# Last layer: the shared FFN computed in fp32 beside the routing, and token rows scattered into and out of expert slots

## The edit

Shared FFN: its weights are loaded whole, long before, and its gate and up products (12 units of a 128-row block and half of the tokens) run in plain fp32 on TensorE between the counting products and the first tile; the down products of five of the eight blocks of 128 tokens follow, each with the transposed residual, and the other three come after the tile loop. The high and low parts of the input are no longer made for this layer.

Rows: each token row gets a tail of eight words that carries the return index, four times the token plus the choice. When the slots are known, 32 indirect stores scatter the rows into `xs` in memory, which ScalarE's queue has filled early in the program with zeros and an index out of bounds. The tile loop loads pairs of row tiles from `xs` with plain loads, in a ring of eight, and scatters each tile's result by its own index to `y_out`; rows with the index out of bounds are dropped. The one-hot matrices and their product are gone. At the end, eight plain loads bring the four results of each token back.

```diff
+XW = C + 8
+NOTOK = K3 * N
+RING = 8
+ORING = 4
+EARLY = 5
+XTILES = MAXTILES + MAXTILES % 2
+UNITS = 2 * CH3
...
+        y_ext = arena[:, 0:2 * TT * XW].rearrange("p (b k c) -> p b k c", b=2, c=XW)
+        shw_at, ring_w = 6 * LN, KC * 2 * I1 + 2 * C
+        shw = arena[:, shw_at:shw_at + CH3 * 3 * C].rearrange("p (j n) -> p j n", n=3 * C)
+        ring_at = ([2 * TT * XW + n * ring_w for n in range(RING - 2)]
+                   + [shw_at + CH3 * 3 * C + n * ring_w for n in range(2)])
+        w13 = [arena[:, at:at + KC * 2 * I1] for at in ring_at]
+        w2 = [arena[0:IH, at + KC * 2 * I1:at + ring_w] for at in ring_at]
...
+        xg = scanbuf[:, 0:RING * XW].rearrange("p (r c) -> p r c", c=XW)
+        yk = arena[:, 0:TT * K3 * C].rearrange("p (k c n) -> p k c n", c=K3, n=C)
...
+        sh_bank = [(ps_w[:, :], ps_m[:, :])] + [(quarter(ps_acc, c, 0), quarter(ps_acc, c, 1)) for c in range(KC)]
+        down_bank = [quarter(ps_acc, c, h) for c in range(KC) for h in range(2)]
...
-            load_chunks(f3, t["w_sh"], 3 * C, range(2))
-
...
+            sp.wait_ge(y_ready, 12)
+            sp.dma_start(shw[:, :, :], t["w_sh"].rearrange("(j p) n -> p j n", p=P)).then_inc(shw_in, 16)
...
+            def load_weights(j, r):
 
                 e = sp.value_load(te_row[0:1, bass.ds(j, 1)], min_val=0, max_val=E3 - 1)
                 if not (isinstance(j, int) and j < RING):
                     sp.wait_ge(o_ps, j - (RING - 1))
-                sp.dma_start(w13[r], t["w13"][bass.ds(e * P, P), :]).then_inc(w13_tile[r], 16)
-                sp.dma_start(w2[r], t["w2"][bass.ds(e * IH, IH), :]).then_inc(w2_tile[r], 16)
+                sp.dma_start(w13[r], t["w13"][bass.ds(e * P, P), :]).then_inc(w_tile[r], 16)
+                sp.dma_start(w2[r], t["w2"][bass.ds(e * IH, IH), :]).then_inc(w_tile[r], 16)
+
+            def load_x(j, r, lap):
+
+                if not (isinstance(j, int) and j < RING):
+                    for n in (r, r + 1):
+                        sp.wait_ge(o_sent[n % ORING], 16 * (RING // ORING * lap + n // ORING) - 16)
+                sp.dma_start(xg[:, r:r + 2, :], xs[bass.ds(j * P, 2 * P), :].rearrange("(r p) c -> p r c", p=P)
+                             ).then_inc(x_pair[r // 2], 16)
 
             for j in range(RING):
-                load_tile(j, j)
+                load_weights(j, j)
+            for b in range(2):
+                sp.wait_ge(xs_sent[b], 16 * TT * K3 // 2)
+            for j in range(0, RING - 2, 2):
+                load_x(j, j, 0)
+            for j in range(RING, 2 * RING):
+                load_weights(j, j % RING)
+                if j % 2 == 0:
+                    load_x(j - 2, (j - 2) % RING, (j - 2) // RING)
...
+            for n in range(ORING):
+                sp.wait_ge(o_sent[n], 16 * len(range(n, MAXTILES, ORING)))
+            back = y_out.rearrange("(k p q) c -> p k (q c)", p=P, q=K3)
+            for k in range(TT):
+                sp.dma_start(yk[:, k, :, :].rearrange("p q c -> p (q c)"), back[:, k, :]).then_inc(yk_in[k], 16)
...
+            def sh_unit(q):
+
+                j, h = divmod(q, 2)
+                if q == 0:
+                    pe.wait_ge(shw_in, 16)
+                    pe.wait_ge(lg_read, 1)
+                elif q == 1:
+                    pe.wait_ge(yt_sb, 2 * TT // 2)
+                elif q >= 3:
+                    pe.wait_ge(sh_h, q - 2)
+                for ps, off in zip(sh_bank[q % 3], (0, C)):
+                    for k in range(KC):
+                        last = mm(ps, shw[:, j, off + k * P:off + (k + 1) * P], quarter(yT, k, h),
+                                  start=(k == 0), stop=(k == KC - 1))
+                last.then_inc(sh_gu, 1)
+
+            def sh_token(k):
+
+                bank = down_bank[k % 4]
+                for c in range(KC):
+                    nc.tensor.transpose(bank[:, c * P:(c + 1) * P], xT[:, c, k * P:(k + 1) * P], ident[:, :])
+                for j in range(CH3):
+                    last = mm(bank[:, C:2 * C], hid3[:, j, k * P:(k + 1) * P], shw[:, j, 2 * C:3 * C],
+                              start=(j == 0), stop=(j == CH3 - 1))
+                last.then_inc(sh_down, 1)
+
+            sh_unit(0)
             for k in range(K3):
                 pe.wait_ge(rank_in, 3 + k)
                 for ps, kind in ((ps_g, 1), (ps_u, 2)):
                     last = mm(ps[:, 0:TT * E3], tri[:, kind, :], oh[:, k, :, :].rearrange("p t e -> p (t e)"),
                               start=(k == 0), stop=(k == K3 - 1))
             last.then_inc(rank_done, 1)
-            for k in range(K3 * TT):
-                if k % TT == 0:
...
+            for q in range(1, UNITS):
+                sh_unit(q)
+            pe.wait_ge(sh_h, UNITS)
+            for k in range(EARLY):
+                if k >= 4:
+                    pe.wait_ge(sh_base, k - 3)
+                sh_token(k)
+            pe.wait_ge(sh_base, EARLY)
...
-            gated(f3, 3, True, lambda j: E + CH1 + CH2, open_shared)
...
+            for k in range(EARLY, TT):
+                if k - EARLY >= 4:
+                    pe.wait_ge(sh_base, k - 3)
+                sh_token(k)
...
+            act.wait_ge(zrow_ready, 2)
+            group = XTILES // 4
+            for n in range(4):
+                act.dma_start(xs[n * group * P:(n + 1) * group * P, :].rearrange("(j p) c -> p j c", p=P),
+                              zrow.unsqueeze(1).broadcast_to([P, group, XW])).then_inc(xs_zero, 16)
...
-            act.wait_ge(f2.h_used, 2 * f2.n)
-            split_in(3, f3, 3 * C)
...
+            for b in range(2):
+                for k in range(TT // 2):
+                    act.wait_ge(yt_ps, k + 1)
+                    nc.scalar.copy(y_ext[:, b, 2 * k:2 * k + 2, 0:C],
+                                   ps_acc[:, k // 2, (k % 2) * HALF:(k % 2 + 1) * HALF]
+                                   .rearrange("p (k c) -> p k c", c=C)).then_inc(yt_sb, 1)
+            for q in range(UNITS):
+                act.wait_ge(sh_gu, q + 1)
+                if q >= 2:
+                    act.wait_ge(sh_h, q - 1)
+                fn(act_s[:, q % 2, :], sh_bank[q % 3][0], ACT.Silu).then_inc(sh_act, 1)
             softmax_exp(4, ex[:, :, :])
+            act.wait_ge(sh_h, UNITS)
+
+            def sh_residual(k):
+
+                act.wait_ge(sh_down, k + 1)
+                nc.scalar.copy(fin[:, k, :], down_bank[k % 4][:, 0:C]).then_inc(sh_x, 1)
+
+            for k in range(EARLY):
+                sh_residual(k)
...
+                    if not (static and j - 2 < ORING):
+                        act.wait_ge(o_sent[(r - 2) % ORING], 16 * (RING // ORING * lap + (r - 2) // ORING))
+                    nc.scalar.copy(o3[:, (r - 2) % ORING, :], o_bank[r % 2]).then_inc(o_sb, 1)
...
+            pool.wait_ge(lg_done, 4)
+            pool.wait_ge(tokidx_ready, K3)
+            pool.wait_ge(xs_zero, 16 * 4)
...
+                b = k % 2
+                if k >= 2:
+                    pool.wait_ge(xs_sent[b], 16 * TT)
+                nc.gpsimd.tensor_copy(y_ext[:, b, :, C].bitcast(I32), tokidx[:, k, :]).then_inc(idx_ready, 1)
+                if k < 2:
+                    pool.wait_ge(yt_sb, 4 * b + 4)
+                if k % 2 == 0:
+                    pool.wait_ge(slots_ready, k // 2 + 1)
+                own_wait(idx_ready, k + 1)
+                for n in range(TT):
+                    nc.gpsimd.indirect_dma_start(
+                        xs, bass.IndirectOffsetOnAxis(ap=slot_i[:, k * TT + n:k * TT + n + 1], axis=0),
+                        y_ext[:, b, n, :], None).then_inc(xs_sent[b], 16)
+
+            def scatter(j, r):
+                own_wait(o_sb, j + 1)
                 nc.gpsimd.indirect_dma_start(
...
+                    y_out, bass.IndirectOffsetOnAxis(ap=xg[:, r, C:C + 1].bitcast(I32), axis=0),
+                    o3[:, r % ORING, :], None, bounds_check=NOTOK - 1, oob_is_err=False
+                ).then_inc(o_sent[r % ORING], 16)
...
-            def gather_back(k):
-
...
...
+            def sh_mult(q):
+
+                j, h = divmod(q, 2)
+                dve.wait_ge(sh_act, q + 1)
+                v.tensor_tensor(hid3[:, j, h * HALF:(h + 1) * HALF], act_s[:, q % 2, :], sh_bank[q % 3][1],
+                                ALU.mult).then_inc(sh_h, 1)
+
+            def sh_add(k):
+
+                dve.wait_ge(sh_x, k + 1)
+                v.scalar_tensor_tensor(fin[:, k, :], down_bank[k % 4][:, C:2 * C], gates[:, k, 0:1], fin[:, k, :],
+                                       ALU.mult, ALU.add).then_inc(sh_base, 1)
...
+                link(v.tensor_tensor(slots4[:, 0:half], oh[:, k:k + half],
+                                     r2[:, :, :].unsqueeze(1).broadcast_to([P, half, TT, E3]), ALU.mult))
                 link(v.tensor_reduce(place_f[:, 0, k * TT:(k + half) * TT],
-                                     slots4[:, k:k + half].rearrange("p k t e -> p (k t) e"), AX.X, ALU.add))
```

(236 more changed lines are left out.)

35 lines of the change are left out of this document (6 added, 29 removed).

## The computation

```python
def _L3_ffn_ref(hidden_states, gate_w, shared_gate_w, w13, w2, se_gate_up_w, se_down_w):
    ...
    x = hidden_states.reshape(-1, H)
    gu = x @ se_gate_up_w.T
    I_sh = se_down_w.shape[1]                      # 704
    shared = jax.nn.silu(gu[:, :I_sh]) * gu[:, I_sh:] @ se_down_w.T
    shared = shared * jax.nn.sigmoid(x @ shared_gate_w.T)
    probs = jax.nn.softmax((x @ gate_w.T).astype(jnp.float32), axis=-1)
    weights, sel = jax.lax.top_k(probs, TOP_K)     # 4 of 60
    cw = jnp.zeros((M, E), jnp.float32).at[jnp.arange(M)[:, None], sel].add(weights)
    def step(acc, ews):
        w13_e, w2_e, cw_e = ews
        gu_e = x @ w13_e.T
        h = jax.nn.silu(gu_e[:, :I]) * gu_e[:, I:]
        return (acc + cw_e[:, None] * (h @ w2_e.T), None)
    sparse, _ = jax.lax.scan(step, jnp.zeros((M, H), jnp.float32), (w13, w2, cw.T))
    return (shared + sparse).reshape(orig_shape)
...
x = x + _L3_ffn_ref(_L3_cond_ref(x, ...), L3_ffn_gate_w, ...)
```

## The kernel as it stood

| what | value |
|---|---|
| time, median of three | 758.31 us |
| span of the profiled execution | 757.0 us |
| busy: TensorE, VectorE, GpSimd, ScalarE | 591.7, 587.4, 368.3, 289.7 us |
| share of DMA engines, 40 slices | `7000001020101000000011549999999999973431` |
| granted TensorE clock, 40 slices, tenths | `9895799959999996999976579999999999999999` |
| bytes moved, mean rate | 95.01 MB, 126 GB/s |
| indirect gathers of token rows, GpSimd | 91, 1049 ns each |
| loads of weights per tile | 352 KB and 176 KB |
| stores of two tiles' results | 45 of 256 KB, 6.6 us to landing |
| sums of the slots, second half, VectorE | 414.09 us, 1.17 long |

### Its profile

The page is one execution under the profiler, slowest core; times in us unless marked ns, Lnnn a source line. Parts: engine busy times, 40 slices in busy tenths (PEclk is TensorE's granted clock), DMA queues, the critical chain, the costliest instruction groups (busy, mean ns, idle before and its releaser), DMA issues.

```text
span 757.0 us, 11556 instructions
## 1 busy us (share of the span) xinstructions
PE 591.7 (78%) x2680; PEld 445.5 (59%) x2680; DVE 587.4 (78%) x1044; ACT 289.7 (38%) x605; POOL 368.3 (49%) x455
## 2 busy tenths in 40 slices
PE   1764789959988986777771189999999999889976
PEld 0553333447666664555560178787788877777654
DVE  6999899967999965899969756667677666663777
ACT  6100400143222353433333056666666665653321
POOL 3420566245766503777604666454445444406880
PEclk9895799959999996999976579999999999999999
DMA  7000001020101000000011549999999999973431
GB/s 236 0 0 1 14 28 28 32 66 23 42 21 42 21 29 28 15 28 28 18 39 55 172 141 301 312 309 310 296 307 317 301 299 283 268 226 112 125 90 57
DMA packets 50290, 95.01 MB, mean 126 GB/s; under 512 B 7165, under 2 KB 21681, under 8 KB 50137
## 3 DMA queue, kind: packets, MB, share of 16 engines
q1 hardware_dynamic: 31977, 66.66, 27.7%
q0 software_dynamic: 5904, 16.13, 8.5%
q10 hardware_dynamic: 12384, 11.93, 4.7%
HBM read 80.67 MB, written 14.03 MB: 125 GB/s over the span
## 4 chain that ended last, share of the span: by engine, by line
PE 41%; DVE 33%; DMA 9%; issue 8%; ACT 4%; POOL 2%; DVEq 1%; SPq 1%; POOLq 0%; ACTq 0%
PE ps_acc L567 10%; DVE rden L1029 5%; PE ps_g L469 5%; PE ps_u L469 5%; PE ps_w L585 4%; PE ps_acc L460 4%; DMA ekvr<-in_w 4%; DVE db L1014 4%; DVE df L1014 3%; PE ps_m L585 3%; PE ps_acc L438 3%; DMA ek<-in_w 3%; DVE work L1172 2%; PE ps_m L373 2%; DMA euk<-in_w 2%
## 5 line engine op out<-in xcount | busy, mean ns | idle before, releaser
L904 POOL DMA_INDIRECT euk<-y_rows,tok_col x91 | 95.4, 1049 | 68.5 <-POOL tok_col L901 63.2
L460 PE MATMUL ps_acc<-hid,w_hi 128*128 128x512 f32 x216 | 74.2, 424 | 30.9 <-DVE hid L1176 29.7
L830 POOL TENSOR_TENSOR w_lo<-wring,w_hi 128x256 fp32r<-128x256 f32 (+1 forms) x54 | 52.6, 988 | 84.2 <-ACT w_hi L678 65.5
L711 ACT CAST hid<-work 128x512 fp32r<-128x512 f32 x54 | 33.5, 620 | 140.3 <-DVE work L1172 140.3
L567 PE MATMUL ps_acc<-hid,xg_hi 128*128 128x352 f32 x182 | 67.5, 371 | 20.2 <-DVE w_lo L1296 8.0
L460 PEld LDWEIGHTS ps_acc<-hid,w_hi 128*128 128x128 f32 x216 | 38.1, 189 | 46.4 <-DVE hid L1176 20.5
L567 PE MATMUL ps_acc<-hid 128*128 128x352 f32 x182 | 59.6, 328 | 0.0
L567 PE MATMUL ps_acc<-w_lo,xg_hi 128*128 128x352 f32 x182 | 59.5, 327 | 0.0
L438 PE MATMUL ps_acc<-work,wring 128*128 128x512 f32 x128 | 57.6, 594 | 0.0
L1029 DVE RECIPROCAL rden<-rden 128x256 f32<-128x256 f32 x32 | 55.7, 1741 | 0.3
L567 PEld LDWEIGHTS ps_acc<-hid,xg_hi 128*128 128x128 f32 x182 | 35.0, 192 | 32.5 <-DVE w_lo L1296 17.8
(11 more groups left out here) (252 smaller groups left out, 1622.7 us busy)
## 6 DMA issues: line engine op xcount, KB each, us to landing
o_rows<-o ACTq DMA_DIRECT2D x45, 256.0 KB, 6.6
euk<-in_w SPq DMA_DIRECT2D x30, 352.0 KB, 6.1
ek<-in_w SPq DMA_DIRECT2D x16, 352.0 KB, 5.9
ekv<-in_w SPq DMA_DIRECT2D x15, 352.0 KB, 6.1
ekvr<-in_w SPq DMA_DIRECT2D x15, 352.0 KB
kv<-in_w SPq DMA_DIRECT2D x15, 352.0 KB, 6.1
euk<-in_w SPq DMA_DIRECT2D x30, 176.0 KB
wring<-in_w_l SPq DMA_DIRECT2D x11, 384.0 KB, 3.0
```

The lines of the kernel that those rows point to most:

```text
L460: last = mm(quarter(ps_acc, c, h), w, x, start=first and n == 0, stop=last_one and n == 2)
L830: nc.gpsimd.tensor_tensor(w_lo[:, slot, cols], wring[:, slot, cols], w_hi[:, slot, cols].bitcast(F32), ALU.subtract).then_inc(f.w_lo, 1)
L904: nc.gpsimd.indirect_dma_start(xg[:, r, :], None, t["y_rows"], bass.IndirectOffsetOnAxis(ap=tok_col[:, r:r + 1], axis=0)).then_inc(x_tile[ ...
```

## Expected

It took TensorE's pace of 2.6 us a tile to bound the loop, with transfers hidden by eight slots. First gate product 470 + loop 237 + draining 4 + end 29 = 740 us, range 723 to 768.

## On the chip

Run time went up by 2.0%.

The changed kernel took 770.79 us (median of four, 767.77 to 771.42) against 757.09 us for the kernel before on the same chip: a ratio of 1.0196, 95% interval 1.0155 to 1.0237. It is slower, by about 2%.

What follows compares the result with a forecast made beforehand.

Steps and rivals of the forecast that it cites:

- three stages: Whole kernel: first gate product near 470 us, tile loop 237 us plus 4 draining, then about 29 us behind it.
- With eight slots I take 2.6 us a tile: Tile loop: with a ring of eight row slots each tile takes 2.6 us, 237 us in all; before, the average was 2.7.
- ten undisturbed tiles: Tile loop before the change: where nothing stalls, ten tiles take 25.9 us (481.0 to 506.9), 2.6 us each.
- 4 for draining: End of the tile loop: draining adds 4 us after the 237 us of tiles, so the loop ends near 711.
- The rival named in the prediction: Tile loop: row loads wait for scatters; at 4 to 5 us each, 3.0 us a tile, kernel 776 us; slower by over 0.5%: 0.21.
- 3.7 us for copy and issue: Tile loop, rival's circle: copy and issue take 3.7 us and must fit with scatter and load into four steps.
- The first gate product near 470: Ahead of the loop: nine shared units (32 us), five token blocks (14.5) and start-up (6) put it 30 us later than before.
- The 32 row scatters, put at 34 us: Ahead of the loop: priced like the earlier gathers at 1.05 us each, they end before the first gate product near 470.
- 29 us behind the loop instead of 72: After the loop: last scatter 3.5 us, 4 MB read back 19, last combine and store 6.

## Looking back

### Why the prediction was wrong

It forecast 740 us, faster than before, and the kernel took 770.79, slower by 2%. Two of its three stages came out near their forecast times, one of them partly by luck; the tile loop didn't, and it decides the sign.

**The main cause.** After the change each tile's return index lies in the tail of its token rows, and the indirect scatter reads it there. A slot for rows may be loaded again only when the scatter of the tile eight earlier has landed, and of these eight steps TensorE's order uses three (a tile's down product comes three tiles behind its transposes) and loading rows in pairs one more, so scatter, load, transposes, gate, down, copy and issue have to fit into four tiles. In the trace of the changed kernel one such turn runs from 531.45 to 544.14 us: scatter, from issue to the next load, 6.2; load of rows until their transposes start 2.9; transposes, gate and down 2.3; copy and issue 1.3; together 12.7 us. Over the loop it is 276.4 us / 91 = 3.04 us a tile, against 2.70 before. Copying the index into a tile of its own, so that a row slot no longer waits for the scatter, took the loop from 276.4 to 243 us and the kernel from 770.8 to 738.8; loading rows tile by tile, which keeps the wait but gives it five steps instead of four, took it to 743.4. Both are faster than before the change (0.977 and 0.9815 of it, both intervals below 1).

**"With eight slots I take 2.6 us a tile" is the step that failed.** It took the pace of ten undisturbed tiles before the change, and judged the ring by weights, which the deeper ring does hide (no wait for weights is left in the loop after), and by bytes, which did fall: the transfers carried 234 GB/s between 520 and 560 us after, where 302 had been carried before. But a row slot comes free only when a store has landed, and a turn of that ring is a sum of latencies. The loop was put at 237 us and 4 for draining, and took 276.4: 35 us more. The first product 4.5 us earlier and an end 1.4 us shorter than forecast bring that down to the 29.5 us by which the span of 769.5 exceeds 740. Nor is 2.6 what TensorE needs: with the index copied aside two gate products follow each other after 2.27 us (515.27, 517.54), and then a load of rows holds it up once in four tiles. That this averages 2.67, near the 2.6 taken, is luck.

**The rival named in the prediction was the right one.** It said that copy and issue (3.7 us), scatter and load must fit four steps, and that with 4 to 5 us for each transfer a tile takes 3.0 us and the kernel 776. Its 3.7 us for copy and issue came as 3.6, transposes and products of the turn counted in. It was written from the right rows, indirect transfers of 6.4 us in the loop before and 2.7 with little traffic, but then being slower was given a chance of about one in five. The circle added up to 11.7 to 13.7 us by its own terms, 2.9 to 3.4 us a tile, and four tiles at 2.6 are 10.4; the sum should have been made with the circle, not with TensorE's pace. The scatter took 5.1 us at the median, nearer to the loaded figure.

**The first gate product near 470** came at 465.5: units and token blocks in fp32 filled TensorE until 462. The 32 row scatters, put at 34 us and hidden behind that work, took 43.2, from 411.55 to 454.75, because 0.3 us and more stands between one issue and the next; they were hidden by a few us only. With the whole shared FFN moved behind the loop the first gate product still came at 458.75, because the 32 row scatters landed at 454 and the first load of rows followed. So of the 26 us that routing grew, 19 would be there without any shared FFN, and it adds 7. What it would cost without the scatters wasn't run.

**29 us behind the loop instead of 72** came as 27.6 instead of 71.9. The gain comes with moving the shared FFN: before, its products fill the chain from the last down product at 685.14 to 744.94, and with the fp32 work behind the loop the kernel took 821.8 us, 51 us more than with it beside the routing. But the sum came right partly by luck. It had 3.5 us for the last scatter, 19 for reading 4 MB back, and 6 for the last combine and store. The chain after doesn't hold the reads at all: they start at 745.33, 3.5 us after the last down product as forecast, and run beside the work that sets the time: the three token blocks of the shared FFN left over (8.2 us), VectorE's 32 weighted sums (15.7 us), and the last store.

The chain before, and below it the chain after:

```profile
685.14 1.40 PE ps_g L469 x6
...
743.53 1.41 PE ps_u L469 x6
```

```profile
742.09 2.59 PE ps_acc L574 x12
...
747.71 2.61 PE ps_acc L574 x12
...
751.15 0.48 DVE yT L1363
...
766.40 0.48 DVE yT L1363
```

### What to carry to other kernels

When a buffer ring is given back by a transfer's landing, add up one whole turn, with latencies as the loaded loop shows them, and divide by the tiles that the turn may span; compare that with the engines' pace before anything else. Loads in pairs take a step from the slack. If only a small part of a buffer is needed late, as an index column here, copy that part aside and let the buffer go early.

### What the hardware showed that wasn't expected

A scatter of few rows isn't short. The 85 scatters between 470 and 730 us wrote 4.23 MB together, 50 KB each on average, and took 5.1 us at the median from issue to landing; one full gather of 128 KB had taken 2.7 with little traffic, and the 32 row scatters ahead of the loop, 135 KB each, took 3.4. Bytes aren't what makes the difference: the seven scatters between 710 and 730 us, which wrote next to nothing (0.00 MB), took 4.9 while the loop's loads went on, and the last four, as empty but with hardly any traffic left, 2.1. The Trainium skill, DMA: Bandwidth & Descriptors, in the section on the anatomy of a DMA on the gpsimd path, gives a fit of 2.0 us plus bytes over 436,000 per us, and puts most of the fixed part down to the confirmation that the last byte has landed. By that fit 50 KB would be an estimated 2.1 us; in this loop, with weights on the same engines, the trace shows more than twice as much, and the trace decides; only the last four come near it. These are the rows of 710 to 730 and of 738 to 770 us:

```profile
q0 software_dynamic: 336, 0.00, 1.1%
...
y_out<-o,scanbuf POOLq DMA_INDIRECT x7, 4.9
```

```profile
q0 software_dynamic: 192, 0.00, 0.4%
...
y_out<-o,scanbuf POOLq DMA_INDIRECT x4, 2.1
```

The issue of a scatter also holds GpSimd longer than the issue of a row scatter ahead of the loop. From the costliest groups of the changed kernel's page (busy us, mean ns):

```profile
L961 POOL DMA_INDIRECT y_out<-o,scanbuf x91 | 139.2, 1530 | 150.1 <-ACT o L828 120.8
...
L955 POOL DMA_INDIRECT xs<-arena,slot_i x32 | 31.7, 991 | 28.3 <-DVE slot_i L1304 17.5
```

Single issues in the loop were either about 0.98 or up to 1.65 us long; what tells them apart wasn't tried. Dropped rows don't: of scatters with next to no rows, the seven between 710 and 730 us took 1.63 us at the median to issue, the last four 0.98.
